# Mix output bias as two full-height matmuls; the residual with its offset made in place during the query products

### What is the reference?

```python
xn = layernorm(x)
x = x + gnn(xn, src, dst) + mix(xn)          # "x1" below

def mix(u):                                  # 1250 x 1250 attention, only its column sums are used
    q, k, v = u @ Wq + bq, u @ Wk + bk, u @ Wv + bv
    att = softmax(q @ k.T)
    att = att / (1e-9 + att.sum(axis=rows))
    out = (v * att.sum(axis=rows)[:, None]) @ Wo + bo
    out = (out - bn_mean) * rsqrt(bn_var + 1e-5) * bn_scale + bn_bias
    return relu(out) + u

u = layernorm(x)
sa = attention(u, 8 heads of 64) @ Wo + bo
h = layernorm(u + sa) * g1 + beta1
out = x + layernorm(h + expert_of_row(h)) * g2 + beta2
```

### What was edited?

The bias row of the mix output (`row_c[:, 3]`, the same in all 128 partitions) is divided by 128 and split into a high row (ScalarE) and a low row (VectorE), both `fp32r` with 128 partitions. Two matmuls of a 128 x 128 block of ones with them take the place of the one-row `f32` matmul. The addition of the offset to x1 moves from heads 1 and 2 to the time ahead of the value weights' split; it is done in `acc` itself, after the stores to `x1_dram`, and stored to `res_dram` from there, after the third qk unit. The load of the first head's operands into the same memory waits for these stores.

```diff
+        bias_row_h = place("bias_row_h", [P, D], F32R, o)
+        bias_row_l = place("bias_row_l", [P, D], F32R, o + 2048)
...
-        res_stage = place("res_stage", [P, 2, D], F32, r_w + 28608)
...
 # SyncE, in the loop over the eight qk units
+                if i == 2:
+                    for t in range(T):
+                        sp.wait_ge(s_resadd, t + 1)
+                        sp.dma_start(res_dram[cols(t), :], acc[0:rows(t), t, :]).then_inc(s_resout, 16)
                 if i == 3:
                     sp.wait_ge(s_store[0], 64)
                     sp.wait_ge(s_store[2], 64)
                     sp.wait_ge(s_spill, 16 * T)
+                    sp.wait_ge(s_resout, 16 * T)
...
-            def residuals(t0, t1):
-                for t in range(t0, t1 + 1):
-                    if t < t1:
-                        if t >= 2:
-                            sp.wait_ge(s_resout[t % 2], 16 * (t // 2))
-                        sp.dma_start(res_stage[0:rows(t), t % 2, :], x1_dram[cols(t), :]).then_inc(s_resin[t % 2], 16)
-                    if t > t0:
-                        v = t - 1
-                        sp.wait_ge(s_resadd, t)
-                        sp.dma_start(res_dram[cols(v), :], res_stage[0:rows(v), v % 2, :]).then_inc(s_resout[v % 2], 16)
...
-                if h in (3, 4):
-                    residuals(5 * (h - 3), 5 * (h - 2))
...
 # GpSimd
             def add_residual(t):
                 r = rows(t)
-                if t == 0:
-                    pool.wait_ge(s_ffnrow, 80)
-                pool.wait_ge(s_resin[t % 2], 16 * (t // 2 + 1))
-                pool.tensor_tensor(res_stage[0:r, t % 2, :], res_stage[0:r, t % 2, :], row_c[0:r, 5, :], ALU.add) \
-                    .then_inc(s_resadd, 1)
+                pool.tensor_tensor(acc[0:r, t, :], acc[0:r, t, :], row_c[0:r, 5, :], ALU.add).then_inc(s_resadd, 1)
...
             for u in range(W_O):
+                if u == W_V:
+                    pool.wait_ge(s_ffnrow, 80)
+                    pool.wait_ge(s_spill, 16 * T)
+                    pool.wait_ge(s_rows_a, A1 + A2)
+                    pool.wait_ge(s_rows, 2 * T - A1 - A2)
+                    for t in range(T):
+                        add_residual(t)
                 pool.wait_ge(s_stage, 16 * (u + 1))
...
-                if h in (1, 2) and j in (5, 8, 11, 15, 17):
-                    add_residual(5 * (h - 1) + (5, 8, 11, 15, 17).index(j))
...
 # TensorE, stage "o"
-            wait_drained(pe, "bvo")
             for t in range(T):
                 o_ = begin(("o", t))[0:rows(t), :]
                 rows_product(o_, act_h, act_l, cols(t), fold_h, fold_l, stop=False,
                              ready=(lambda k: pe.wait_ge(s_fold, k + 1)) if t == 0 else None)
-                end(pe.matmul(o_, ones[0:1, 0:rows(t)], row_c[0:1, 3, :], start=False, stop=True), ("o", t))
+                if t == 0:
+                    pe.wait_ge(s_biasrow, 1)
+                pe.matmul(o_, ones[:, 0:rows(t)].bitcast(F32R), bias_row_h[:, :], start=False, stop=False)
+                end(pe.matmul(o_, ones[:, 0:rows(t)].bitcast(F32R), bias_row_l[:, :], start=False, stop=True), ("o", t))
...
 # ScalarE
+            wait_drained(act, "bvo")
+            act.activation(bias_row_h[:, :], row_c[:, 3, :], ACT.Copy, scale=1.0 / P).then_inc(s_biashi, 1)
             sqrt_of_variance(0, A2)
...
 # VectorE
             wait_drained(dve, "bvo")
+            dve.wait_ge(s_biashi, 1)
+            dve.scalar_tensor_tensor(bias_row_l[:, :], row_c[:, 3, :], 1.0 / P, bias_row_h[:, :].bitcast(F32), ALU.mult, ALU.subtract) \
+               .then_inc(s_biasrow, 1)
```

More of the change, by code:

```diff
@@ L403, in gps_layer @@
         s_braw, s_bias = sem("expert_biases_in"), sem("expert_biases_split")
-        s_resin = [sem("residual_in%d" % i) for i in range(2)]
-        s_resout = [sem("residual_out%d" % i) for i in range(2)]
-        s_resadd = sem("residual_with_offset")
+        s_resout, s_resadd = sem("residual_out"), sem("residual_with_offset")
+        s_biasrow, s_biashi = sem("mix_bias_row"), sem("mix_bias_hi")
         s_wg, s_rconst = sem("router_weights_in"), sem("router_constants")
@@ L622, in split_output_weights @@
                     pool.wait_ge(s_bias, 10)
-                    for i in range(2):
-                        pool.wait_ge(s_resout[i], 16 * (T // 2))
                 if part == 0:
@@ L706, in _ @@
                 if h == 0:
-                    pool.wait_ge(s_spill, 16 * T)
-                    pool.wait_ge(s_rows_a, A1 + A2)
-                    pool.wait_ge(s_rows, 2 * T - A1 - A2)
+                    pool.wait_ge(s_resout, 16 * T)
                 elif h == 1:
```

### What did one profiled run look like?

One profiled execution on the slowest core, in us unless ns is written; L12 is line 12 of the kernel. 1 busy time (PEld: TensorE's weight loads), 2 busy tenths in 40 slices (PEclk: granted clock), 3 DMA queues, 4 the chain that ended last, 5 costly groups with the idle time before them and its releaser, 6 DMA issues.

```text
span 1082.1 us, 14864 instructions
## 1 busy us (share of the span) xinstructions
PE 947.5 (88%) x5037; PEld 741.0 (68%) x5037; DVE 738.8 (68%) x1315; ACT 401.3 (37%) x733; POOL 373.6 (35%) x425
## 2 busy tenths in 40 slices
PE   2979999999999999899789788887989889975993
PEld 1835565566888876588678677776878768774771
DVE  7466877876127557523578798988889866763687
ACT  2201011111122210412557576666667646224450
POOL 4420000000400042003105796869567465105562
PEclk9989999999999999899999999999999999956997
DMA  7210000000110001458800334130230221623450
GB/s 238 78 39 1 1 1 0 1 1 1 40 39 1 1 4 75 144 160 263 224 1 2 77 92 118 63 96 18 68 82 11 84 73 41 253 76 117 137 157 16
DMA packets 25507, 78.29 MB, mean 72 GB/s; under 512 B 5323, under 2 KB 5331, under 8 KB 23140
## 3 DMA queue, kind: packets, MB, share of 16 engines
q1 hardware_dynamic: 20164, 63.58, 18.9%
q0 software_dynamic: 4080, 11.48, 3.5%
q10 hardware_dynamic: 1200, 2.40, 1.0%
HBM read 54.31 MB, written 22.62 MB: 71 GB/s over the span
## 4 chain that ended last, share of the span: by engine, by line
PE 68%; DVE 18%; ACT 6%; issue 3%; POOL 3%; DMA 0%; DVEq 0%; SPq 0%; ACTq 0%; POOLq 0%
PE psum L824 12%; PE psum L894 10%; PE psum L835 8%; PE psum L953 6%; PE psum L910 4%; PE psum L999 3%; DVE pr_l L1811 3%; PE psum L1020 3%; DVE piece_neg L1742 3%; PE psum L1021 3%; PE psum L1000 2%; PE psum L1042 2%; PE psum L1167 2%; PE psum L1038 2%; ACT psum L1238 2%
## 5 line engine op out<-in xcount | busy, mean ns | idle before, releaser
L689 POOL CAST pr_h<-pr 128x626 fp32r<-128x626 f32 (+3 forms) x160 | 143.0, 899 | 145.9 <-ACT pr L1333 143.0
L1742 DVE TENSOR_REDUCE piece_neg<-psum 128x1 f32<-128x626 f32 (+3 forms) x160 | 127.7, 804 | 43.4 <-PE psum L1000 42.6
L1811 DVE TENSOR_TENSOR pr_l<-pr,pr_h 128x626 fp32r<-128x626 f32 (+3 forms) x160 | 148.2, 931 | 12.8 <-POOL pr_h L689 12.3
L1333 ACT ACTIVATE pr<-psum 128x626 f32<-128x626 f32 (+3 forms) x160 | 110.8, 693 | 104.2 <-PE psum L1021 103.5
L700 POOL CAST w_h<-stage 128x2048 fp32r<-128x2048 f32 x8 | 15.2, 1906 | 332.0 <-PE psum L824 228.2
L1577 DVE TENSOR_SCALAR hot_src<-iota,edge_t 125x1280 bf16<-125x1280 f16 x177 | 100.8, 570 | 36.3 <-PE psum L894 19.1
L1238 ACT ACTIVATE psum<-psum,piece_neg 128x626 f32<-128x626 f32 (+3 forms) x160 | 119.9, 749 | 7.4 <-DVE piece_neg L1742 6.6
L894 PE MATMUL psum<-hot_src,hot_dst 125*128 125x512 bf16 x531 | 111.8, 353 | 8.6 <-DVE hot_dst L1579 8.6
L894 PEld LDWEIGHTS psum<-hot_src,hot_dst 125*128 125x128 bf16 x531 | 40.2, 99 | 76.7 <-DVE hot_dst L1579 51.2
L1042 PE MATMUL psum<-pr_l,val 128*64 128x314 f32 (+3 forms) x320 | 74.9, 316 | 9.8 <-DVE pr_l L1811 9.6
L999 PE MATMUL psum<-big 128*128 128x314 f32 (+1 forms) x200 | 65.1, 335 | 18.3 <-ACT psum L1238 12.2
(11 more groups left out here) (354 smaller groups left out, 2261.4 us busy)
## 6 DMA issues: line engine op xcount, KB each, us to landing
stage<-in_w_all SPq DMA_DIRECT2D x10, 1024.0 KB, 4.8
qk_dram<-big SPq DMA_DIRECT2D x32, 320.0 KB, 4.4
experts<-in_w_experts SPq DMA_DIRECT2D x8, 1024.0 KB, 8.7
big<-qk_dram SPq DMA_DIRECT2D x20, 320.0 KB, 8.5
stack_x<-qk_dram SPq DMA_DIRECT2D x12, 320.0 KB, 7.7
big<-qk_dram SPq DMA_DIRECT2D x5, 640.0 KB, 5.1
acc<-in_x SPq DMA_DIRECT2D x9, 256.0 KB, 4.3
x_dram<-acc SPq DMA_DIRECT2D x9, 256.0 KB
```

The costliest lines, as they stand in the source:

```text
L689: pool.tensor_copy(pr_h[0:r, i % DEEP, 0:w], pr[0:r, i % DEEP, 0:w]).then_inc(s_phi, 1)
L1333: act.activation(pr[0:r, i % DEEP, 0:w], o_[0:r, at0:at1], ACT.Exp).then_inc(drained["S"], 1)
L1742: dve.tensor_reduce(piece_neg[0:rows(a), h % 2, a, c:c + 1], o_[0:rows(a), at0:at1], AX.X, ALU.max, negate=True) \
L1811: dve.tensor_tensor(pr_l[0:r, i % DEEP, 0:w], pr[0:r, i % DEEP, 0:w], pr_h[0:r, i % DEEP, 0:w].bitcast(F32), ALU.subtract).then_inc(s_plo, 1)
```

### How fast was the old version?

| what | value |
|---|---|
| median of 3 runs | 1086.6 us (1084.5 to 1087.27) |
| profiled execution, its time / its span | 1084.16 us / 1082.1 us |
| TensorE matmuls busy | 947.5 us, 88% |
| VectorE busy | 738.8 us, 68% |
| ScalarE busy | 401.3 us, 37% |
| GpSimd busy | 373.6 us, 35% |
| chain that ended last | PE 68%, DVE 18%, ACT 6%, issue 3%, POOL 3% |
| `pr_l` subtraction of VectorE, line 1811, 160 times | mean 931 ns |
| granted TensorE clock, 40 slices | 1.0 or 0.9 in all but two slices |

### Faster or slower?

New time over old: 0.985, so faster.

The kernel after takes 1069.93 us (median of 4 runs, 1067.36 to 1073.62) where the kernel before takes 1086.93 us (4 runs): 17.0 us less, ratio 0.985, 95% interval 0.9816 to 0.9885. The profiled executions have spans of 1067.0 and 1082.1 us, 15.1 us apart. The forecast was 1077.3 us with a range down to 1072.5, so the direction was right and the gain was larger than forecast.

The account below looks back on a forecast made before the run. TensorE was taken to limit stage o, and GpSimd's additions colliding with VectorE to slow heads 1 and 2. Savings of 5.3 + 4 = 9.3 us off 1086.6 us gave 1077.3 us, range 1072.5 to 1082.

Parts of the forecast that it names:

- two fp32r matmuls cost 0.49 us: Stage o, limited by TensorE: two fp32r bias matmuls, 0.245 us each, replace the f32 bias row's two passes of 1.05 us.
- A tile saves 0.56 us and ten save 5.6 us: Stage o: the cheaper bias row shortens each of ten tiles by 0.56 us, 5.6 us in all.
- VectorE ... may hand back 0.3 us: Stage o: VectorE's extra statistics at the ninth tile may lose 0.3 us of the tiles' saving.
- 5.3 us forecast: Stage o: the sum of the bias change, 5.6 us saved on ten tiles with 0.3 us handed back.
- I take 4 us for the additions: Heads 1 and 2: removing GpSimd's ten additions, which collide with VectorE, saves 4 us of a 4.9 us slowness.
- The yardstick: Pace of four heads from the turn ahead of head 3, 44.7 us each, against 47.1 us for heads 1 and 2.
- Their new place costs little: Ahead of the value weights' split: the moved additions find GpSimd idle and VectorE with slack in every qk unit.
- the ten stores delay it by some 4 us: The load of the first head's operands, issued at 487.68 us, is delayed some 4 us by the ten stores.
- The 28 us: Before the change, the first scores start 28 us after the issue of the load of the first head's operands.

### Why was the prediction right in direction and too small?

**Main cause of the gain.** Ten GpSimd additions of 128 x 512 left heads 1 and 2, where VectorE had little slack (busy 41.2 of 47.9 us in head 2). Put back alone, without their transfers, they restored the heads' old times: heads 1 to 4 took 187.32 us, against 187.29 us before the change and 177.03 us after it, and the kernel took 1078.43 us. That is 10.3 us in the traces and 8.5 us by the medians. The second part, 6.0 us, is the bias matmul, which alone brought the kernel from 1086.84 to 1080.3 us.

**The mix output's product (stage o) is bound by TensorE, two fp32r matmuls cost 0.49 us: right** (0.23 + 0.24 us), though once the tiles are shorter VectorE and ScalarE stand in the chain of waits there too.

**"A tile saves 0.56 us and ten save 5.6 us": mis-sized.** It was 0.80 us (3.99 to 3.19 us). The f32 matmul of one row made its neighbours dearer too: the twelve matmuls beside it took 2.94 us, 2.72 us without it, and 2.94 us again in the kernel after with the one-row matmul put back.

**"VectorE ... may hand back 0.3 us": mis-sized.** Of 8.0 us only 6.0 us arrived (56.12 to 50.16 us up to the query products). About 1.0 us went to GpSimd's 4.61 us subtraction of two SBUF operands (the key weights' low part), beside which one VectorE addition took 4.49 us instead of 0.69 us. Before the change the same collision (4.74 us for that addition) left TensorE's tiles without a gap, since a tile lasted 3.99 us. With the subtraction replaced by a memset the stretch was 49.14 us. The other 1.0 us, by the chain of waits, was never on the path: ScalarE's normalisation of the first eight tiles (5.9 us) covers the last tile of the product. That part was not tried. That the sum came close, 5.3 us forecast and 6.0 us measured, is luck: the two errors all but cancelled.

**"I take 4 us for the additions": the step that failed.** The mechanism, GpSimd's additions colliding with VectorE, was right; the size was 10.3 us. Heads 1 and 2, 47.1 us each, were compared with the four stretches behind them at 44.7 us each, as if those were free of the additions. That gave 4.9 us, of which 0.9 us were taken off for the bias splits in head 1. The yardstick was wrong in two ways. The tenth addition starts 4 us behind the turn ahead of head 3 (706.63 and 702.56 us; the turn is a transpose of TensorE, one ahead of each head), and the clock of heads 3 and 4 was 0.96 instead of 1.00; without the additions heads 3 and 4 became 2.0 and 1.1 us shorter, 3.1 us in all that the comparison could not see. And heads 1 and 2 have less other work than head 3, in which the output weights are split: freed, they take 43.8 and 43.2 us, not 44.7, which is 2.3 us more, and as head 1 is below the yardstick with its splits in it, the 0.9 us were not to be taken off. So 4.0 + 0.9 + 2.3 + 3.1 = 10.3 us. The base of comparison carried a part of the cost that it was to measure.

**What the additions cost, taken apart.** Put in place of the additions at the same steps, two one-input copies a step, with the same GpSimd time in heads 1 and 2 (73.0 us busy, 73.3 us with additions), cost 2.8 us there against 7.2 us for additions. Three copies a step (78.6 us busy) cost 4.8 us. So GpSimd's busy time does not set the loss. VectorE's follows it: in heads 1 and 2 VectorE was busy 76.1 us in the kernel after, and 1.7, 3.3 and 6.6 us more with two copies, with three copies and with the additions. If that time counts in full, 0.7 to 1.5 us are left for all else, GpSimd's late roundings among it; this is argued from the sums, and no run separates the two. Over heads 1 to 4 the two copies a step cost 5.6 us, 2.5 of them in head 4, which has no copies, at a clock of 0.93.

By the Trainium skill's page "SBUF — State Buffer", section "Who interferes with whom", a VectorE instruction with two SBUF inputs contends with a GpSimd instruction that reads SBUF, not with one that only writes it, and the loser is blocked for the whole instruction. By that rule copies hold VectorE as well, only for a shorter time each (0.4 to 0.6 us an instruction where an addition takes 1.3 us). The traces agree on who contends: VectorE operations with two SBUF inputs took 4.49 us beside the 4.61 us subtraction, 2.31 us beside a one-input conversion of 1.89 us, and 0.69 us beside a memset; the operation with PSUM as one input took 0.75 us beside a subtraction. That the block lasts for the whole instruction fits the first two, where VectorE ended 0.54 us after GpSimd, and not another pair: beside a 5.40 us GpSimd operation on a tile in place a VectorE subtraction of two SBUF inputs took 2.89 us and ended 1.2 us before it. As a one-input instruction holds VectorE too, the copies do not spare it by their one input alone. Whether their shorter length is the reason was not tried.

**The clock.** The granted clock is TensorE's, at 1.2 or 2.4 GHz here. In head 2 of the kernel before TensorE had waited for VectorE's build of the next head's operands, and then ran 3.5 us at the lower level (three windows of the kernel before, in the columns of the heads' windows):

```profile
659.50:663.20 3.70, 1.56 (x10) 1.10 (x8) 3.57 (x5) 1.45 (x3) 2.32 (x3) 1.00 0.66 208
663.20:666.70 3.50, 3.48 (x13) 3.41 (x14) 2.60 (x4) 1.45 (x3) 0.71 (x1) 0.51 1.00 249
666.70:670.00 3.30, 3.30 (x25) 3.21 (x24) 2.32 (x4) 2.37 (x5) 1.77 (x2) 1.00 1.03 220
```

At half clock 13 matmuls took 3.5 us, and right after it 25 took 3.3 us. Heads 2, 3 and 4 each had one such stretch before, and none after; head 4, which differs in nothing else that the windows show, was 1.14 us longer with it. That is no fixed price: with three copies at each step head 4 had such a stretch too (clock 0.96) and was only 0.12 us longer. Nor are the stretches bound to the additions: with two copies at each step the clock was 0.96, 0.96 and 0.93 in heads 2 to 4. Why a given head falls and another does not stays open. Over the whole kernel before, five of the 40 slices show a clock under 0.9 (0.8 twice, 0.7, 0.6 and 0.5), and not two as its table has it.

**"Their new place costs little": right.** GpSimd made the ten additions from 450.0 us in 13.0 us, and the query products took 55.47 us against 55.43 us before. The load of the first head's operands was issued 40.2 us behind the start of the query products instead of 34.4 us, 5.9 us later, where the prediction had the ten stores delay it by some 4 us. The first scores started 18.4 us behind that issue (488.74 and 507.16 us), and TensorE did not wait for the load. The 28 us that the prediction gave for this distance before the change was 24.2 us in the trace (487.68 and 511.93 us), which changes nothing in the outcome.

### What carries over to other kernels?

Before an engine's work is called free because that engine is idle there, look at which instructions of its neighbour read two SBUF operands at that time: ten GpSimd elementwise operations of 1.3 us cost about 1 us each in a pipeline where VectorE had little slack, and nothing in a stage that runs on TensorE with slack on VectorE. When a stage without the suspected cost serves as the yardstick, check its clock and its other work first. And a single `f32` matmul among `fp32r` ones costs more than its own row shows: compare the whole tile's period.

### What did the runs show of the hardware?

- A one-row `f32` matmul of 512 columns, two matmul records in the trace, took 1.05 us, and the twelve `fp32r` matmuls next to it 2.94 us in place of 2.72 us; two `fp32r` matmuls over 128 rows took 0.47 us.
- A VectorE addition with both inputs in SBUF that began inside a GpSimd subtraction of 128 x 2048 ended 0.5 us after that (418.39 and 417.85 us, 4.49 us instead of 0.69 us long); beside a GpSimd memset of the same tile it took 0.69 us.
- A one-input GpSimd instruction held VectorE in the same way: beside a conversion of 128 x 2048 (1.89 us) a VectorE operation on two SBUF inputs took 2.31 us and ended 0.54 us after it.
- The additions themselves took 1.30 us each where they stand now (13.0 us for ten) and 1.27 to 2.40 us each in heads 1 and 2.
- A stretch of some 3.5 us at the lower clock went with 1.14 us more in one head and with 0.12 us more in the same head of another kernel.
- Heads 1 to 4 repeat closely from run to run (187.29, 187.39 and 187.32 us in three kernels with the additions; 177.03, 177.03 and 177.33 us in three without), while the totals of one kernel scatter by 3 to 6 us; the stretches between turns told more than the medians.
